# Loads, tables and residuals moved, and matmuls that nothing reads added, in a one-core attention and expert layer

## The diff under test

The identity and the small tables get semaphores of their own, and the tables' transpose moves from the start to the end of the first stage. SyncE's loop over chunks is unrolled, and the loads of the first group's q and k are issued one chunk later, behind the next load of x. SyncE signals the weights of experts 0 to 4 before it waits for the gathers and issues the loads of experts 5 to 7; before, it signalled all eight behind those. On DVE, the residual additions and the list additions stand ahead of a step's first maximum instead of behind its first or second. On PE, `run_on` puts matmuls whose result nothing reads (128x512, bf16) between the jobs behind the last group.

```diff
             load_x(0, 0)
-            sp.dma_start(identF[:, :], ident).then_inc(weights_in, 16)
+            sp.dma_start(identF[:, :], ident).then_inc(ident_in, 16)
...
-                sp.dma_start(tabs[at:at + rows.shape[0], :], rows).then_inc(weights_in, 16)
+                sp.dma_start(tabs[at:at + rows.shape[0], :], rows).then_inc(tabs_in, 16)
...
-            def chunk(b, f, last):
-
-                if not (isinstance(b, int) and b == B - 1):
+            def chunk(b, f):
+
+                if b < B - 1:
                     sp.wait_ge(xn_s, 2 * b + f + 1)
                     load_x(b + 1, f)
-                for i in range(4):
-                    ...
-                if isinstance(b, int) and (b, f) == (0, 1):
+                if (b, f) == (1, 0):
                     for g in range(2):
                         sp.wait_ge(parts_out[g], 64)
                     load_group(0, 0)
-            chunks_of(sp, chunk)
+                for i in range(4):
+                    ...
+            for b in range(B):
+                for f in range(2):
+                    chunk(b, f)
...
             sp.sem_inc(packed_done, 1)
+            for e in range(5):
+                sp.wait_ge(w_in[e], 32)
+                sp.sem_inc(w_ready, 1)
             sp.wait_ge(gat_in[UNROLL - 1], 16)
             sp.wait_ge(yt_ready, 2 * CH)
             for e in range(5, E):
                 load_weights(e)
-            for e in range(E):
+            for e in range(5, E):
                 sp.wait_ge(w_in[e], 32)
                 sp.sem_inc(w_ready, 1)
...
             copy_xt(1, 0)
-            act.wait_ge(tab_ready, 1)
-            act.copy(tabT[:, :], ps[:, 6, 0:TABS]).then_inc(tab_sb, 1)
...
             chunks_of(act, chunk)
+            act.wait_ge(tab_ready, 1)
+            act.copy(tabT[:, :], ps[:, 6, 0:TABS]).then_inc(tab_sb, 1)
...
+                if between is not None:
+                    between(-1)
                 for h in range(HG):
                     maximum(n, s, h)
...
-                            if s in (0, 2) and h == 0:
+                            if s in (0, 2) and h == -1:
                                 residual(two, s // 2)
...
-                        if four is not None and s == 6 and h == 1:
+                        if four is not None and s == 6 and h == -1:
                             add_list(four)
...
-            pe.wait_ge(weights_in, 16 * 8)
+            pe.wait_ge(ident_in, 16)
...
             turn(1, 0)
-            transpose(ps[:, 6, 0:TABS], tabs[0:TABS, :], TABS).then_inc(tab_ready, 1)
-            pe.wait_ge(tab_sb, 1)
+            pe.wait_ge(weights_in, 16 * 3)
...
             pe.wait_ge(v_sb, 2 * CH)
+            pe.wait_ge(tabs_in, 16 * 4)
+            transpose(ps[:, 6, 0:TABS], tabs[0:TABS, :], TABS).then_inc(tab_ready, 1)
...
+            def run_on(count):
+
+                for _ in range(count):
+                    pe.matmul(ps[:, 6, :], identB[:, :], onesB[:, :].unsqueeze(1).broadcast_to([P, 4, P]),
+                              start=True, stop=True)
+
             pe.wait_ge(max_s, 4 * NS)
+            pe.wait_ge(tab_sb, 1)
             groups_of(group)
...
             turn_output(NG - 1, 1)
+            run_on(5)
             turn_attention(CH - 1, 0)
             turn_attention(CH - 1, 1)
+            run_on(2)
             project(CH - 1, 0)
...
             affinity(CH - 2)
+            run_on(6)
             turn_y(CH - 1, 0)
             turn_y(CH - 1, 1)
+            run_on(2)
             affinity(CH - 1)
+            run_on(3)
             rank(CH - 2)
+            run_on(3)
             fill_list(CH - 3)
+            run_on(3)
             rank(CH - 1)
             count_rows()
+            run_on(6)
             fill_list(CH - 2)
+            run_on(3)
             last_tiles()
             number_tiles()
+            run_on(8)
             fill_list(CH - 1)
+            run_on(3)
             choose_ids()
...
+            run_on(14)
             turn_tokens(0, 0, 1)
             up(0, 0)
```

More of the change, by code:

```diff
@@ L331, in layer_kernel @@
         weights_in = sem("weights_in")
+        ident_in, tabs_in = sem("ident_in"), sem("tabs_in")
         CONSTS = 13
@@ L588, in chunk @@
                     load_group(0, 0)
-            chunks_of(sp, chunk)
+                for i in range(4):
+                    sp.wait_ge(part3_s, 8 * b + 4 * f + i + 1)
+                    dst = qk_dram[i // 2, :, b * D + (i % 2) * P:b * D + (i % 2 + 1) * P, f * HALF:(f + 1) * HALF]
+                    sp.dma_start(dst.rearrange("a p t -> p a t"),
+                                 parts[:, f, i].rearrange("p (a t) -> p a t", a=3)).then_inc(parts_out[f], 16)
+            for b in range(B):
+                for f in range(2):
+                    chunk(b, f)
             load_group(1, 1)
@@ L1188, in between @@
                                 row_means(two)
-                        if four is not None and s == 6 and h == 1:
+                        if four is not None and s == 6 and h == -1:
                             add_list(four)
                         if three is not None:
-                            if s == 1:
+                            if s == 1 and h >= 0:
                                 pick(three, h)
@@ L1199, in group @@
                     else:
-                        for h in range(HG):
+                        for h in range(-1, HG):
                             between(h)
```

## What the kernel has to compute

```python
x = x + attn(_layernorm(x))            # 16 heads of 16, causal, ALiBi, softmax, output projection wo
xn0 = _layernorm(x).reshape(-1, D)     # 4096 tokens
eid = jnp.argmax(xn0 @ centroids.T, axis=-1)
alpha = sigmoid(sum(xn0 * centroids[eid], axis=-1))
xln = norm(xn0) * ln_g[eid] + ln_b[eid]
for e in range(E):
    h = relu(xln @ w1[e] + b1[e])
    ffn = ffn + onehot[:, e:e + 1] * (h @ w2[e] + b2[e])
x = x + xn0 + alpha * ffn
```

## Baseline

| | before |
|---|---|
| median of 3 runs | 1057.79 us (1057.52 to 1058.68) |
| the profiled execution | 1057.02 us, its span 1055.2 us |
| PE busy in the span | 965.0 us (91%) |
| DVE, ACT, POOL busy | 674.4, 468.3, 447.6 us |
| mean granted clock of TensorE | 0.958 |
| chain that ended last, PE lines 1684 and 1666 (experts) | 13% and 13% of the span |
| PE busy, tenths, slices 28 to 31 of 40 (26.4 us each) | 9, 8, 5, 3 and then 9 |

### Its profile

The page is one execution under the profiler, slowest core; times in us unless marked ns, Lnnn a source line. Parts: engine busy times, 40 slices in busy tenths (PEclk is TensorE's granted clock), DMA queues, the critical chain, the costliest instruction groups (busy, mean ns, idle before and its releaser), DMA issues. The chain is left out here.

```text
span 1055.2 us, 18246 instructions
## 1 busy us (share of the span) xinstructions
PE 965.0 (91%) x5473; PEld 517.9 (49%) x5474; DVE 674.4 (64%) x2124; ACT 468.3 (44%) x861; POOL 447.6 (42%) x754
## 2 busy tenths in 40 slices
PE   5989899999999899899899999853999999999996
PEld 3555333333434343434344344542667667667664
DVE  4576988888887777777777874271444444444442
ACT  2433166666666457566656666430222222222221
POOL 4444223333266574676656667721222222222231
PEclk9999689999999998999999999955999999999999
DMA  6764655433456417407524517747111111111100
GB/s 215 158 227 150 121 62 63 62 44 57 46 63 95 69 22 120 63 7 120 62 48 78 61 47 234 217 124 257 47 50 45 36 53 41 44 52 32 40 20 4
DMA packets 68011, 88.52 MB, mean 84 GB/s; under 512 B 9900, under 2 KB 52255, under 8 KB 67747
## 3 DMA queue, kind: packets, MB, share of 16 engines
q1 hardware_dynamic: 62948, 75.04, 35.1%
q0 software_dynamic: 4992, 12.61, 3.9%
HBM read 63.88 MB, written 26.10 MB: 85 GB/s over the span
## 5 line engine op out<-in xcount | busy, mean ns | idle before, releaser
L959 ACT ACTIVATE arena<-ps 128x1024 f32<-128x1024 f32 (+3 forms) x384 | 295.6, 813 | 133.8 <-PE ps L1422 132.5
L1070 DVE CUSTOM_DVE_ANT_0 ps<-ps,maskF 128x512 f32<-128x512 f32 (+3 forms) x512 | 242.1, 512 | 75.3 <-PE ps L1369 71.5
L1369 PE MATMUL ps<-arena 99*128 99x512 bf16 (+3 forms) x768 | 236.2, 343 | 30.5 <-DVE mx L1070 9.3
L1422 PE MATMUL ps<-arena 102*128 102x512 bf16 (+3 forms) x768 | 193.2, 333 | 0.9 <-DVE mx L1070 0.7
L1369 PEld LDWEIGHTS ps<-arena 99*128 99x128 bf16 x768 | 74.2, 98 | 227.9 <-DVE mx L1070 88.6
L1073 DVE TENSOR_REDUCE mx<-ps 128x1 f32<-128x512 f32 x256 | 164.4, 685 | 29.7 <-PE ps L1369 28.2
L1441 PE MATMUL ps<-arena 128*32 128x512 f32 (+3 forms) x1536 | 164.5, 500 | 0.0
L773 POOL TENSOR_SCALAR_AFFINE_SELECT arena<-arena 128x512 f32<-128x512 f32 x128 | 81.7, 639 | 173.6 <-ACT arena L959 172.6
L1666 PE MATMUL ps<-arena 128*128 x312 | 142.4, 600 | 10.6 <-SPq L659 10.2
L1684 PE MATMUL ps<-arena 128*128 x624 | 147.3, 379 | 1.0 <-ACT arena L1023 1.0
L836 POOL DMA_INDIRECT arena<-packed_tokens,ids x39 | 40.3, 1033 | 239.4 <-DVE arena L1303 224.8
(11 more groups left out here) (150 smaller groups left out, 932.7 us busy)
## 6 DMA issues: line engine op xcount, KB each, us to landing
arena<-qk_parts SPq DMA_DIRECT2D x192, 128.0 KB
arena<-in_L_ffn_w_dram SPq DMA_DIRECT2D x16, 1024.0 KB, 11.7
qk_parts<-arena SPq DMA_DIRECT2D x32, 384.0 KB, 2.5
packed_tokens<-arena SPq DMA_DIRECT2D x8, 1026.0 KB, 8.6
arena<-in_L_attn_x_dram SPq DMA_DIRECT2D x16, 512.0 KB, 5.2
arena<-mrows SPq DMA_DIRECT2D x96, 4.0 KB, 1.7
b2r<-in_L_ffn_b_dram SPq DMA_DIRECT2D x1, 1024.0 KB
arena<-packed_tokens,ids POOLq DMA_INDIRECT x39, 3.4
```

Source lines behind the costliest of these rows:

```text
L959: act.activation(probs[s % 3][:, 2 * p:2 * p + 2, c:], ps[:, 2 * p:2 * p + 2, c:], ACT.Exp).then_inc(exp_s, 1)
L1070: dve.tensor_tensor_reduce(src, src, maskF[:, HALF - w:], 1.0, LOW, ALU.add, ALU.max, dst).then_inc(max_s, 1)
L1369: pe.matmul(ps[:, score_bank(n, s, h), 0:chunk_cols(s)], q_aug[u][0:KS, t // 4, h, (t % 4) * P:(t % 4 + 1) * P], k_aug[u][0:KS, h, c * HAL ...
L1422: mm = pe.matmul(ps[:, h, c:], k_aug[u][0:KE, h, kt * P:(kt + 1) * P], q_aug[u][0:KE, half, h, c:], start=True, stop=not (s in DIAG and st ...
```

## A guess before measuring

TensorE was taken to bound the first, middle and expert stages, a chain of short jobs over all engines the stretch before the first expert tile. Terms summed to -18.6 us, 17.5 kept: 1040.3 us, range 1035 to 1047 (8 in 10).

## On the chip

Run time went down by 3.3%.

The changed kernel took 1024.0 us (median of 4 runs, 1020.39 to 1025.12) beside 1058.17 us for the kernel before (1057.52 to 1058.68): the ratio is 0.9672 with a 95% interval of 0.9646 to 0.9697, 34 us less. The profiled execution took 1020.39 us, the fastest of the four, its span 1018.6 us; so the two traces stand 36.5 us apart, a little more than the medians.

The account below looks back on a forecast made before the run.

Parts of the forecast that it names:

- the moved residuals and list additions free banks earlier: DVE's residual and list additions, put ahead of a step's first maximum, give PSUM banks back sooner: -0.5 us.
- SyncE's signal that the first experts' weights are there: Before the first expert product: signalled ahead of the load issues for experts 5 to 7, it ends 10.22 us idle: -9.4 us.
- The fourth tile's late gather: Expert stage: loads of experts 5 to 7 beside the first tiles may delay this gather; so 17.5 of 18.6 us kept.
- SyncE's 13 issues for the first group's q and k: First stage: from 39.27 us they stand ahead of a load of x that chunk 4 needs; moving them: -3 us.
- The start without the wait for the last table: Kernel start: PE waits 10.94 us for the last table, normalised rows are there about 1.3 us earlier: -1.3 us.
- The jobs behind the last group at full clock: Tail after the last group: transposes and centroid scores took about twice their full-clock time; added matmuls give -2.5 us net.
- The first expert product at full clock: Start of the expert stage: the product took 5.53 us, later ones 3.60; `run_on` keeps the clock up: -1.9 us.

## Review

### Why the prediction was wrong

The direction was right, but 1024.0 us lies below the forecast of 1040.3 and its range of 1035 to 1047. The step that failed is a single term: "the moved residuals and list additions free banks earlier: -0.5 us". The term named the right mechanism; its size was far too small, and no working stood behind it. This order of DVE's work is the main cause of the measured outcome. With that part of the change alone the kernel before fell from 1057.26 to 1040.28 us, 17.0 us; with that part alone taken back, the changed kernel rose from 1024.0 to 1037.6 us; with the residual moved the other way, one maximum later, the kernel before rose to 1067.17 us.

The mechanism: PE's short jobs and the score chunks write to three banks of PSUM, the memory for PE's results, and PE asks for the banks in strict turn. DVE empties them: it takes the row maxima of score chunks, adds the residual to a projection, and adds up the lists of tokens. It gave the banks back out of turn, a maximum of the next chunk before the residual or the list that stood earlier in the ring. PE then waited for the older bank while the newer one lay free. In the loop over the groups PE waited 8.7 us for ten residuals and 4.3 us for four list additions, 13.0 us in all, in the trace of before, and 0 in the changed kernel. DVE's work is the same; it was done in what had been DVE's own wait for the first chunk. The waits for the maxima grew by 2.6 us meanwhile, and PE's idle time in the loop fell by 10.7 us of the 18.1 us that the loop became shorter. The prediction took TensorE, busy nearly all of the time there, for the bound of the loop, and counted none of these waits; such a busy share hides waits of about a microsecond.

The other 7.4 us are busy time of PE for the same 3422 matmuls, and most of it is the lower clock: behind the first 20 us of the loop, which both kernels run at 1.2 GHz, the trace of before has 13.7 us at 1.2 GHz, the changed kernel's none. With PE busy all through them these 13.7 us hold 6.8 us more than they would at 2.4 GHz, an estimate from the two clocks. Of the eight traces of this case, the five with the old order had 6.8 to 17.1 us at 1.2 GHz there, the three with the new one 0 to 3.4 us; three with the old order, the kernel before among them, had them at the same place of the work. That the waits bring the clock down is thus borne out by how they go together, but it is not shown: the clock was not isolated from the waits, and with the same 13.0 us of waits the trace with the signal of the weights moved alone had 6.8 us at the low clock, half as much as that of before. The Trainium skill, in "TensorE: Matmul & The Clock Gate", section "A second HAM failure mode: psum-queue depth-cycling", tells of a kernel in which short idle times of PE between groups of matmuls, as PSUM banks go round, made the clock swing between full and half rate; these traces agree as far as they go, with waits of at most 1.5 us in 13.0 to 17.4 us of such waits in the old orders.

The other terms, each as it was put, and what came:

- SyncE's signal that the first experts' weights are there, moved ahead of slow issues of loads; "with the signal ahead, the product follows the transpose by about a microsecond: -9.4 us": right. 9.3 us between the two traces, and 9.0 us with the signal alone moved (1057.26 to 1048.22 us). The fourth tile's late gather beside the loads cost 1.0 us, of which 0.4 us came back where the kernel before had a stall of its own; 1.1 us had been kept back for it.
- SyncE's 13 issues for the first group's q and k, which stood ahead of a load of x, -3 us: the mechanism was right, the size was half. The matmuls of the chunk after it start at 59.81 us instead of 66.54; 0.3 us of these 6.7 were there before, so the part is 6.4 us, and 7.6 us in the medians with this part alone (1051.06 us against 1058.7). Besides 4.55 us of idle time the kernel before lost 1.8 us in the matmuls right after it, which ran slower (1.42 and 5.02 us, elsewhere 1.04 and 3.62). The prediction had counted less than the idle time that it read.
- The start without the wait for the last table, -1.3 us: about right over all traces. PE began 1.16 us earlier (9.78 instead of 10.94), and in this pair 0.28 us of it were left at the next transposes, since the changed kernel has six slow first matmuls of 512 columns (1.02 to 1.05 us in the mean, later ones about 0.6) where the kernel before has four. That is chance of the pair: the three traces with the early start reach these transposes at 21.02 to 21.89 us, the five with the old one at 22.02 to 22.99, on average 1.05 us apart.
- The jobs behind the last group at full clock, held there by matmuls whose result nothing reads, -2.5 us: the trace says 3.1 us. Yet without the added matmuls the changed kernel took 1023.81 us in its runs, and 1024.0 with them, so this gain is in one pair of traces only.
- The first expert product at full clock, -1.9 us: it failed. The product took 5.39 us instead of 5.53. The added matmuls end before the gather lands; PE is idle for 2.43 and 1.19 us, and the granted clock is 0.57 in the 4 us from 693 us. Without the added matmuls it took 6.62 us in the changed kernel, 5.53 in the kernel before and 5.72 there with the signal moved; that they shorten it at all is not shown, and later products take 3.60.

With these parts alone (the order on DVE -17.0, the signal -9.0, SyncE's order -7.6) the sum is -33.6 us, where the whole change gave -34.2; within the intervals, of 2 to 3 us either way for each, nothing that was left out of these three has to be worth anything. The order on DVE is worth less when it is taken out of the changed kernel, 13.6 us in the medians though 18.0 in the loop of the traces, and why the two differ stays open.

### What to carry to other kernels

Where buffers go round in a ring, the engine that frees them should work through them in the order in which they were taken; a job put "in between, after the first" holds the ring up by one step each time, and the engine that waits is another one. Before a moved line is counted as small, look at the view of waits for that line: here two rows (8.7 us and 4.3 us) held what the busy share hid. A signal that stands behind slow issues of DMAs in the same queue should go ahead of them if what it signals is already there, and a load that feeds the bounding engine ahead of loads that are needed much later.

### What the runs showed that was not expected

An idle stretch costs more than itself: after 4.55 us without work, the next 24 short matmuls took 6.44 us instead of 4.66, at a mean granted clock of 0.72 (60.48 to 66.54 us of the kernel before). The lower clock in the group loop came at the same work in three of the four kernels whose loop has the order of before (10 us at 0.50 to 0.51, some 270 us behind the first group's maxima), so it is hardly chance alone; the fourth, with the signal of the weights moved alone, had it elsewhere and for 6.8 us. And single traces are a poor measure of a few microseconds: the changed kernel's four runs span 4.7 us, and its trace is of the fastest.
